# Attention projection weights loaded as f32 by SyncE and cast by ScalarE, in place of casting DMAs issued by GpSimd

**Profiler page.** How to read it: one execution, slowest core, us unless ns; L and a number is a source line. 1 busy time by engine, 2 the same in 40 slices (tenths; PEclk the granted TensorE clock), 3 DMA queues, 4 the chain that set the end, 5 groups by cost and what they waited for, 6 DMA issues and landing times.

```text
span 4965.5 us, 54188 instructions; the slowest of 8 cores (4940.4 to 4965.5 us)
## 1 busy us (share of the span) xinstructions
PE 3400.7 (68%) x16152; PEld 1591.3 (32%) x16152; DVE 900.5 (18%) x2356; ACT 880.3 (18%) x2012; POOL 47.9 (1%) x116
## 2 busy tenths in 40 slices
PE   3333456598895456698895356598896355698896
PEld 1111123343342123343342123343342123343342
DVE  1111123211111122211111122211110123211110
ACT  1233221110011321210011421210010421110010
POOL 0100000000000000000000000000000000000000
PEclk9965567799998677799998677799998677799998
DMA  4333321124436101124426101124526101124526
GB/s 89 73 68 69 68 69 56 63 77 136 156 94 198 50 19 52 68 73 136 159 86 209 42 27 51 69 72 132 161 79 214 43 30 51 61 72 125 171 75 201
DMA packets 205902, 464.94 MB, mean 94 GB/s; under 512 B 22849, under 2 KB 23873, under 8 KB 205634
## 3 DMA queue, kind: packets, MB, share of 16 engines
q1 hardware_dynamic: 176258, 371.28, 24.0%
q10 hardware_dynamic: 18432, 67.12, 3.4%
q0 software_dynamic: 10944, 23.07, 3.2%
HBM read 398.46 MB, written 85.98 MB: 98 GB/s over the span
## 4 chain that ended last, share of the span: by engine, by line
PE 53%; DMA 10%; issue 8%; DVE 7%; PEldq 7%; ACT 7%; PEld 4%; ACTq 2%; DVEq 2%; SPq 0%; POOL 0%; POOLq 0%
PE psB L648 13%; PE psB L659 13%; PE psB L704 10%; DMA wd_buf<-scr_d 5%; PEldq L180 5%; PE psB L560 4%; PEld psT L176 3%; PE psB L387 3%; PE psB L585 2%; DMA xa_stage<-scr_xa 2%; PE psB L405 2%; PE psB L443 2%; PEldq L754 2%; ACT xn_stage L366 2%; ACTq L506 2%
## 5 line engine op out<-in xcount | busy, mean ns | idle before, releaser
L648 PE MATMUL psB<-xn_fm,wg_buf 128*128 128x512 bf16 x3072 | 700.6, 381 | 9.6 <-DMA wg_buf<-scr_g 7.4
L659 PE MATMUL psB<-xn_fm,wu_buf 128*128 128x512 bf16 x3072 | 694.4, 379 | 0.0
L667 ACT ACTIVATE sil_buf<-psB 128x1024 bf16<-128x1024 f32 x192 | 196.7, 1025 | 1622.6 <-PE psB L158 1622.5
L176 PE MATMUL psT<-ident,xn_stage 128*128 128x128 bf16 x512 | 102.3, 264 | 522.7 <-ACT xn_stage L366 421.7
L659 PEld LDWEIGHTS psB<-xn_fm,wu_buf 128*128 128x128 bf16 x3072 | 300.6, 98 | 362.5
L648 PEld LDWEIGHTS psB<-xn_fm,wg_buf 128*128 128x128 bf16 x3072 | 294.0, 98 | 354.3 <-issue 19.3
L704 PE MATMUL psB<-wd_buf,k_fm 128*128 128x512 bf16 x1024 | 266.3, 424 | 193.4 <-DMA wd_buf<-scr_d 120.7
L176 PE MATMUL psT<-ident,attn_q 128*128 128x128 bf16 x544 | 120.6, 261 | 352.6 <-ACT attnT_g L150 209.6
L176 PE MATMUL psT<-ident,arena 128*128 128x128 bf16 x576 | 149.4, 262 | 215.2 <-DVE arena L148 99.8
L704 PE MATMUL psB<-wd_buf,arena 128*128 128x512 bf16 x1024 | 236.2, 381 | 34.8 <-DMA wd_buf<-scr_d 33.3
L704 PE MATMUL psB<-wd_buf,v_tm 128*128 128x512 bf16 x1024 | 232.8, 379 | 27.7 <-DMA wd_buf<-scr_d 27.1
(11 more groups left out here) (82 smaller groups left out, 2578.5 us busy)
## 6 DMA issues: line engine op xcount, KB each, us to landing
wd_buf<-scr_d SPq DMA_DIRECT2D x576, 256.0 KB, 3.4
wg_buf<-scr_g SPq DMA_DIRECT2D x192, 256.0 KB, 2.6
wu_buf<-scr_u SPq DMA_DIRECT2D x192, 256.0 KB, 2.8
x_stage<-x_in SPq DMA_DIRECT2D x64, 512.0 KB, 4.3
xa_stage<-x_in SPq DMA_DIRECT2D x64, 512.0 KB, 4.4
scr_xa<-xa_stage ACTq DMA_DIRECT2D x64, 512.0 KB, 2.7
xa_stage<-scr_xa SPq DMA_DIRECT2D x64, 512.0 KB, 5.5
out<-out_stage ACTq DMA_DIRECT2D x64, 512.0 KB, 3.1
```

The costliest lines, as they stand in the source:

```text
L176: lambda e, s=src, p=psT[slot], pr=pr, fr=fr: e.transpose(p[0:fr, 0:pr], s, ident[:]),
L648: em.op("tensor", lambda e, dc=dc, p=p, t0=t0, pa=pa, th=th: e.matmul(psF[2 * pa + th][:, 0:512], wg_buf[:, p * 1024 + dc * 128: p * 1024 ...
L659: em.op("tensor", lambda e, dc=dc, p=p, t0=t0, pb=pb, th=th: e.matmul(psF[2 * pb + th][:, 0:512], wu_buf[:, p * 1024 + dc * 128: p * 1024 ...
L667: t_sil = em.op("scalar", lambda e, pa=pa: e.activation(sil_buf[:, 0:1024], psB3[pa][:, 0:1024], AF.Silu, scale=DEQ), [tokf] + silup_free[ ...
```

**Old kernel.**

| | us |
|---|---|
| median of 3 runs | 5277.79 |
| lowest and highest | 4966.72, 5400.39 |
| the profiled execution | 4967.02 |
| its span, slowest core | 4965.5 |
| PE busy | 3400.7 (68%) |
| DVE busy | 900.5 (18%) |
| ACT busy | 880.3 (18%) |
| POOL busy | 47.9 (1%) |

**Computes.**

```python
xn = _layernorm(x, axis=-1)
x = x + attn(xn, w_qkv, w_out, b_out) + ffn(xn, w_gate, w_up, w_down)

# attn: x (32, 2048, 1024), w_qkv (1536, 1024), w_out (1024, 512), all f32
qkv = jnp.einsum('bnd,ed->bne', x, w_qkv)
q, k, v = jnp.split(qkv, 3, axis=-1)
sim = jnp.einsum('bid,bjd->bij', q, k) * 512 ** -0.5
attn = jax.nn.softmax(jnp.where(causal, sim, -max), axis=-1)
out = jnp.einsum('bij,bjd->bid', attn, v)
return jnp.einsum('bnd,od->bno', out, w_out) + b_out

# ffn: the int32 weights (hidden 3072) are scaled by 1/127
h = silu(x @ wg.T) * (x @ wu.T)
return h @ wd.T
```

**Modification.** The 12 loads of w_qkv and the 8 loads of w_out move from GpSimd's queue to SyncE's. They no longer cast: each lands as f32 in one of the four slots of `x_stage`, and a ScalarE copy casts it into the bf16 tile where the DMA put it before. A slot is loaded again once its copy is done. The x tiles of the first sequence wait for the same slots. The copies stand in ScalarE's program ahead of the transposes that read them.

```diff
+        xs_free = [[], [], [], []]
         for blk in range(12):
-            ldtoks.append(dma("gpsimd", nat12(blk),
-                              w_qkv[blk * 128:(blk + 1) * 128, :],
-                              waits=wd_done if blk < 4 else [], sem="GL"))
+            sl4 = blk % 4
+            lf = dma("sync", x_stage[:, sl4 * D:(sl4 + 1) * D],
+                     w_qkv[blk * 128:(blk + 1) * 128, :],
+                     waits=xs_free[sl4] + (wd_done if blk < 4 else []))
+            ct = em.op("scalar", lambda e, blk=blk, sl4=sl4: e.copy(
+                nat12(blk), x_stage[:, sl4 * D:(sl4 + 1) * D]), [lf], inc="SE")
+            xs_free[sl4] = [ct]
+            ldtoks.append(ct)
...
-        w1 = [ev[-1]]
         ldo = []
         for ob in range(8):
-            ldo.append(dma("gpsimd", v_tm[:, 4096 + ob * 512: 4096 + (ob + 1) * 512],
-                           w_out[ob * 128:(ob + 1) * 128, :], waits=w1 + ev, sem="GL"))
-            w1 = []
-            ev = []
+            sl4 = ob % 4
+            lf = dma("sync", x_stage[:, sl4 * D: sl4 * D + 512],
+                     w_out[ob * 128:(ob + 1) * 128, :],
+                     waits=xs_free[sl4] + (ev if ob == 0 else []))
+            ct = em.op("scalar", lambda e, ob=ob, sl4=sl4: e.copy(
+                v_tm[:, 4096 + ob * 512: 4096 + (ob + 1) * 512],
+                x_stage[:, sl4 * D: sl4 * D + 512]), [lf] + (ev if ob == 0 else []), inc="SE")
+            xs_free[sl4] = [ct]
+            ldo.append(ct)
+        ev = []
...
-        x_stage_free = [[], [], [], []]
+        x_stage_free = [list(t) for t in xs_free]
```

**Forecast.** The prediction took the first sequence's start to be paced by transposes and their copies out of PSUM. It added +21 us for w_qkv and -1 us for w_out to 4967 us, giving 4987 us, range 4968 to 5012.

**Effect.**

| | before | after |
|---|---|---|
| median of 23 runs, us | 5147.68 | 4989.09 |
| lowest and highest, us | 4963.52, 5400.39 | 4969.97, 5420.32 |
| the profiled execution, us | 4967.02 | 4992.04 |
| its slowest core's span, us | 4965.5 | 4990.3 |
| its fastest core's span, us | 4940.4 | 4952.4 |

The change made the kernel 0.3% slower, some 15 us; that is inside 2%, but outside the uncertainty. Some executions of either kernel have one or both dies at a lower granted clock and take up to 9% longer; the plain medians mix both kinds in different shares, so they must not be compared, and the ratio leaves those executions out.

What follows compares the result with a forecast made beforehand.

Steps and rivals of the forecast that it cites:

- the transposes start near 185 instead of 164: +21 us: Start of the w_qkv transposes: PE waits for twelve loads and ScalarE copies, three rounds of four at 10 us each.
- The change removes nothing from that path: First-sequence transposes and their copies out of PSUM: all of that work stays, at about 1.02 us a pair.
- estimate 0 to -2 us: w_out transposes, 25 us before: two rounds of 256 KB loads with short copies cost about the same, w_gate being gone.
- The w_gate loads sharing the DMA engines with w_qkv: First round of w_qkv loads: four w_gate loads now share DMA engines already 87% busy; no separate size given.
- The sum of +20 us on 4967: Whole kernel: +21 us for w_qkv and -1 us for w_out on the profiled execution, or 0.4%.
- The x loads did land in time: x loads of the first sequence: they come later but land during the w_out transposes; no size given.
- The strongest way to the other side: Faster uncast loads free ScalarE by 171 us (+7), w_out saves 8 us of waits: 4966 us or slightly below.

**Why the prediction was right in its mechanism, and where its terms were off.**

The main cause of the 0.3% is shown: twelve ScalarE casts, each of which waits for its load, stand ahead of the first ScalarE copy out of PSUM, and PE waited 23.97 us for that copy with ready blocks in SBUF. With the casts interleaved block by block, and the same loads, slots and casts, the wait was gone and the first pass over x started at 240.5 us, against 252.7 after the change and 237.9 before.

The prediction said, point by point:

- "the transposes start near 185 instead of 164: +21 us", from three rounds of four loads at 10 us each. Right in place and size: from the first issue at 153.24 us to the end of the twelfth cast passed 31 us, and the second pair was copied out at 185.03 instead of 165.81 us, +19.2. (The first pair ran at 159.5, as foreseen, to no use.)
- "The change removes nothing from that path", so the transposes then run at the old pace of 1.02 us a pair. This is the step of the sum that failed: the pace was taken over from the kernel before without a look at what the casts change in PE's waits, its term was set at 0, and it measured -4.9 us. The pair shrank to 0.91 us because the second transpose of a pair lost a semaphore wait. Dropping such waits in the kernel before, with no other edit, gave the same pair and moved the first pass over x from 237.9 to 232.7 us.
- w_out about even, "estimate 0 to -2 us". It measured +0.4 us: PE's 9.5 us of waits for w_out loads (the prediction had about 8) gave way to a wait of 4.4 us for the first cast, one of 5.7 us for ScalarE to finish the other casts, and 1 us between, while the last 12 pairs took 11.4 us instead of 12.8, again by the shorter pair. The sign was off, by too little to matter. The same queue order acts here on a smaller scale.
- The w_gate loads sharing the DMA engines with w_qkv: named, and not priced on its own. Held back, they gave 6.5 us. That something else leaves the same stretch was not seen: the four x loads, which now wait for the slots. With w_out alone moved, and so the x loads behind it, the w_qkv transposes started at 157.1 instead of 163.9 us (medians of eight cores). That the x loads are what made this difference is read from the traces; no run moved them alone.
- The sum of +20 us on 4967: it was about +15, 1.003 instead of 1.004. On core 7 the start of the first pass over x moved by 14.8 us, made up of +19.2, -4.9 and +0.4 (rounded), where +21, 0 and -1 were forecast. The x loads did land in time; on core 7 the first pass started right after the last w_out copy.
- The strongest way to the other side, with ScalarE free by 171 us: it was free at 184. Even with the w_gate loads held back it was 177.

The base of the number is a second fault. 4987 us was worked out on the profiled execution of 4967.02 us, and the text says so; but the time stated for the kernel before was a median of 5277.79 us. Set against that median, 4987 reads as a forecast of 5.5% less, while the argument foretold 0.4% more. A forecast of so small a change should give the ratio and its base, not the time alone.

**What to carry to other kernels.**

An engine that drains PSUM must not get a batch of other work ahead of the drains in its program: each piece belongs next to the block that needs it, and a trace shows the fault as one long PE wait that ends with that engine's copy while operands lie ready. Count also what a moved transfer lets go early and what it holds back: here the w_gate loads, let go early, cost about 6 us, and the x loads, held back, seem to have given about as much (in the run that moved w_out alone, and not tested by themselves); neither was what the edit was about. In a chain of very short instructions a wait that an earlier instruction on the same engine has already made is not free, here 0.11 us a pair of transposes: drop it. By these figures (an estimate; no run tried it) the 92 pairs of w_down behind its first block would lose some 10 us of load waits in the same way.

**What the runs showed of the hardware that was not expected.**

A satisfied second semaphore wait between two 128x128 transposes cost 0.11 us, a tenth of the pair's whole cycle of 1.02 us, and a third one in the w_down transposes about as much again (cycle 1.13 us). It counted only between the two transposes, not ahead of the first. And the ScalarE cast of 128x1024 f32 from SBUF took 1.04 to 1.05 us, where the normalizing pass of the same shape, with scale and bias from a tile, took 1.24 us.
